# A narrower distance window for the attention heads of a fused attention and ternary-FFN layer

**Trace summary.** The page is one execution under the profiler, slowest core; times in us unless marked ns, Lnnn a source line. Parts: engine busy times, 40 slices in busy tenths (PEclk is TensorE's granted clock), DMA queues, the critical chain, the costliest instruction groups (busy, mean ns, idle before and its releaser), DMA issues.

```text
span 2286.9 us, 22644 instructions; the slowest of 8 cores (2244.1 to 2286.9 us)
## 1 busy us (share of the span) xinstructions
PE 1450.0 (63%) x5304; PEld 511.1 (22%) x5304; DVE 1008.7 (44%) x1639; ACT 755.4 (33%) x1150; POOL 164.0 (7%) x276
## 2 busy tenths in 40 slices
PE   0004444557757576766558644549999999519998
PEld 0001111111211121211112111114444444204443
DVE  3005767464477764257765221105555555501110
ACT  0762222356644457775465510011222111000000
POOL 2000111100011110001110000000000000000000
PEclk9997666655656575667576767769999999859999
DMA  5764655332334553436450069991010110195971
GB/s 168 239 205 151 181 166 168 122 115 90 115 94 144 156 154 118 124 110 172 117 155 6 18 125 143 155 234 34 37 47 38 43 41 38 53 234 134 153 143 56
DMA packets 277124, 274.25 MB, mean 120 GB/s; under 512 B 208258, under 2 KB 224770, under 8 KB 276996
## 3 DMA queue, kind: packets, MB, share of 16 engines
q1 hardware_dynamic: 252164, 188.90, 36.5%
q0 software_dynamic: 20224, 67.12, 7.8%
q10 hardware_dynamic: 4608, 16.78, 3.4%
HBM read 155.32 MB, written 67.11 MB: 97 GB/s over the span
## 4 chain that ended last, share of the span: by engine, by line
PE 42%; DVE 22%; DMA 15%; ACT 9%; issue 7%; SPq 3%; DVEq 1%; POOL 0%; ACTq 0%; POOLq 0%
PE pb L920 9%; PE pb L831 9%; PE pb L809 8%; DVE fa L529 7%; DMA s_acc<-fa 6%; ACT ba L583 6%; PE pb L448 5%; PE pb L503 4%; DMA fa<-w_gate 3%; DVE ba L770 3%; SPq L189 2%; PE pb L570 2%; DVE ba L732 2%; DVE ba L730 2%; DVE ba L735 2%
## 5 line engine op out<-in xcount | busy, mean ns | idle before, releaser
L583 ACT ACTIVATE ba<-pb,fa 128x512 bf16<-128x512 f32 (+2 forms) x522 | 339.0, 649 | 213.7 <-PE pb L570 171.3
L503 PE MATMUL pb<-ba 128*65 128x512 bf16 x502 | 230.6, 553 | 158.3 <-DVE ba L597 115.2
L759 PE MATMUL pb<-ba 128*128 128x512 bf16 x256 | 92.2, 525 | 295.2 <-DVE ba L360 170.7
L920 PE MATMUL pb<-ba 128*128 128x512 bf16 x992 | 222.9, 383 | 73.2 <-DMA ba<-s_md 73.2
L529 DVE RECIPROCAL fa<-fa 1x512 f32<-1x512 f32 x64 | 213.8, 3341 | 50.0 <-ACT fa L524 44.7
L809 PE MATMUL pb<-ba 128*128 128x512 bf16 x896 | 216.4, 382 | 17.8 <-DVE fa L795 17.8
L831 PE MATMUL pb<-ba 128*128 128x512 bf16 x896 | 215.8, 381 | 15.8 <-DMA ba<-s_mu 15.8
L570 PE MATMUL pb<-ba 64*128 64x512 bf16 (+2 forms) x502 | 136.3, 509 | 125.4 <-DVE ba L544 124.3
L819 ACT ACTIVATE fa<-pb,fa 128x512 f32<-128x512 f32 x128 | 88.0, 687 | 356.3 <-PE pb L813 356.3
L841 DVE SCALAR_TENSOR_TENSOR fa<-pb,fa 128x512 f32<-128x512 f32 x128 | 96.1, 751 | 150.9 <-PE pb L835 150.6
L920 PEld LDWEIGHTS pb<-ba 128*128 128x128 bf16 x992 | 97.7, 99 | 193.3 <-issue 78.6
(11 more groups left out here) (101 smaller groups left out, 1289.7 us busy)
## 6 DMA issues: line engine op xcount, KB each, us to landing
fa<-w_gate SPq DMA_DIRECT2D x64, 512.0 KB, 4.5
fa<-w_up SPq DMA_DIRECT2D x64, 512.0 KB, 3.8
fa<-w_down SPq DMA_DIRECT2D x64, 512.0 KB, 4.0
fa<-x SPq DMA_DIRECT2D x32, 512.0 KB, 5.6
s_n<-ba POOLq DMA_DIRECT2D x32, 512.0 KB, 2.9
fa<-w_in SPq DMA_DIRECT2D x24, 512.0 KB, 5.6
s_mg<-ba POOLq DMA_DIRECT2D x32, 256.0 KB, 4.4
s_mu<-ba POOLq DMA_DIRECT2D x32, 256.0 KB, 4.2
```

The source lines that it names most:

```text
L503: g = B.op("tensor", lambda e, ob=B.P[obank], k=ki2, hh=h2, pb=pbuf2, f1=first, l1=lastk: e.matmul(ob[0:65, :], v_sb[:, 1040 * k + 65 * hh ...
L583: eg.append(B.op("scalar", lambda e, b=Sb, q=qg0, g0=gw, a=wlo, c=col, pb=pbuf, jj=j: e.activation(out=pb[:, q - 512 * jj:q - 512 * jj + g ...
L759: B.em("tensor", lambda e, b=Pb, cc=c, t=ts_, hh=half: e.matmul(b[:], xn_fm[cc][:, 128 * t:128 * t + 128], wv_sb[:, 1024 * cc + 512 * hh:1 ...
L920: B.em("tensor", lambda e, b=Pb, cc=c, lt=tl, hh=half, nf=n2f: e.matmul(b[:], nf[cc][:, 128 * lt:128 * lt + 128], md[cc][:, 512 * hh:512 * ...
```

**Timings so far.**

| | us |
|---|---|
| time, median of 2 | 2303.72 (2296.97 to 2310.47) |
| the profiled execution | 2288.42 |
| its span (slowest core) | 2286.9 |
| normalization and V (first Q and K at 418.8) | 0 to about 419 |
| attention | about 419 to 1345 |
| out-projection, transposes | about 1345 to 1547 |
| gate and up, down | about 1547 to 2287 |

**Computes.**

```python
xn = layernorm(x)
x + attention(xn) + ffn(xn)

# attention: 16 heads of 64, causal, ALiBi
scores = einsum('bhqd,bhkd->bhqk', q, k) / sqrt(64)
scores = scores + slope[h] * (key_pos - query_pos)   # -inf where key_pos > query_pos
out = softmax(scores) @ v ; out @ w_out + b_out      # slope[h] = 2 ** (-(h + 1) / 2)

# ffn: activations rounded to 8 bits by token, weights to {-1, 0, 1} times their mean magnitude
gate = silu(bitlinear(xn, w_gate)); up = bitlinear(xn, w_up)     # 1024 -> 4096
return bitlinear(gate * up, w_down)                              # 4096 -> 1024
```

**Modification.** The window of each head shrinks from `127 + 45/slope` to `127 + 25/slope` keys. Keys beyond it are left out of the softmax.

```diff
-WTH = [127.0 + 45.0 / s for s in SLOPES]
+WTH = [127.0 + 25.0 / s for s in SLOPES]
```

**Predicted.** The prediction had three engines (ScalarE, TensorE, VectorE) taking turns in pacing the attention. It took 22 us for removed steps less 7 us for moved chunks, about 15 us off, giving 2289 us, range 2272 to 2306 us.

**After the run.** The edit saved 0.84% of the run time.

| | before | after |
|---|---|---|
| time, median | 2300.1 us (20 runs) | 2284.55 us (21 runs) |
| ratio, with its 95% interval | | 0.9916 (0.9892 to 0.9939) |
| the profiled execution, slowest core's span | 2286.9 us | 2281.2 us |
| mean span of the 8 cores in that execution | 2259.6 us | 2248.4 us |

The kernel is 0.8% faster. 0.9916 of 2300.1 us is 19 us less; the interval goes from 14 to 25 us. The ratios, and the mean spans in the next paragraph, leave out executions in which one die was disturbed; the medians don't.

The account below looks back on a forecast made before the run.

Parts of the forecast that it names:

- 22 us if all of them lie on the chain: Attention: the 28 removed steps, ten pairs at 1.56 us and eight singles at 0.78 us, save 22 us if all on the chain.
- Little but an earlier start: Much of attention head pairs 2 and 3: where VectorE paces, a removed step brings little but an earlier start; no separate size.
- 7 us given back: Attention: 8 quantization chunks moving from head pairs 1-4 into 6-7 cost up to 18 us, mostly matched; 7 us net was deducted.
- The way to the other side: Attention: moved chunks fall on the chain in pairs 6-7, removed steps lay in VectorE's shadow: 18 us added, about 2315 us.
- The stages behind only start earlier: Out-projection, gate and up, and down, behind the attention: they start earlier and their length doesn't change.

**Why the prediction was right.**

**The cause of the outcome.** Leaving out 28 of 502 attention steps shortened the attention by 12.4 us (913.0 to 900.6 us), and the kernel got faster by 14 to 25 us. The steps were on the chain of waits: with no quantization piece in the attention (all of them done behind it) the same change took 22.8 us off (801.3 to 778.5 us). The pieces that ride along (the FFN weights' quantization, issued beside the attention's steps) took 10.4 us of it back: what the 131 of them add to the attention is 913.0 - 801.3 = 111.7 us before and 900.6 - 778.5 = 122.1 us after. 9.4 of these 10.4 us came without any step removed, when only the pieces stood in the halves in which the change puts them (913.0 to 922.4 us); from there the 28 steps were worth 21.8 us (922.4 to 900.6 us). Which property of the order costs it stays open (below). TensorE's granted clock isn't it: the change took 19.1 us of TensorE's busy time with the pieces and 16.9 us without.

**The time.** 2289 us was forecast from a time before of 2303.7 us, 15 us off; measured were 2284.55 us, against 2300.1 us, with a ratio that says 19 us (14 to 25). The attention's 12.4 us is 0.54%, a little under the interval's lower end of 0.61%. The traces are of one execution each; over all executions that the ratio uses, the mean span of the eight cores fell by 18 us (2265.2 to 2247.4), so a single pair of traces falls short of the kernel's gain, and where the other 5 us lie stays open. The forecast started from a time before that was 3.6 us high.

**"22 us if all of them lie on the chain", ten pairs at 1.56 us and eight single steps at 0.78 us.** The sum was right: 22.8 us without pieces. The split was miscounted: by the plans two positions lose both heads' steps and 24 steps go singly, 14 of them the only step of their position. As a single step was priced at half a pair, the sum doesn't notice (28 x 0.78), and that it came out is partly luck: a position with one head took 1.1 us in the trace, and some of the removed ones stood where TensorE waited for reciprocals anyway. By pair the price failed: without pieces the 12 steps of pair 4 gave 6.5 us instead of 9.4, the three single steps of pair 5 gave 5.4 us instead of 2.3, and with three steps fewer pair 2 got 1.3 us longer. In the last block of pair 4, 8 steps gave 4.7 us instead of 6.2, because TensorE then waited 4.37 us instead of 2.12 us at its start for the products behind the reciprocals.

**"Little but an earlier start" in pairs 2 and 3, where VectorE paces.** Right for a kernel in which the pieces stay: with the steps removed and every half of a pair issuing as many pieces as before, pair 2 went from 102.6 to 102.9 us and pair 3 from 118.3 to 118.4 us. The reason holds for pair 3 alone: without pieces its 7 steps were worth 5.3 us, while pair 2 gained nothing from its 3 steps even then. In pair 3 VectorE was busy for 90 of 118 us, 20 roundings of 2.22 us and 8 reciprocals of 3.34 us among it, while the reciprocals waited behind roundings. In the changed kernel these pairs did get shorter (by 5.3 and 3.8 us), because pieces left them: with all steps kept and only the pieces moved they got 4.5 and 3.3 us shorter.

**7 us given back, the net of 8 pieces that move from pairs 1 to 4 into pairs 6 and 7.** This is the term that was mis-sized: 10.4 us. Its mechanism was only half right. Pairs 6 and 7 did grow, by 7.2 us, where 8 pieces arrived. But undoing the move gives nothing back. When the pieces were held in their halves the attention was 905.4 us (spread evenly) or 903.9 us (at the end of the half), not shorter than the 900.6 us of the changed kernel. Moving them in the kernel with all its steps did cost 9.4 us (913.0 to 922.4 us, kernel ratio 1.0051). So the two effects don't add: the 28 steps were worth 7.6 us (9.1 with the other spacing) with the pieces in their old halves, and 21.8 us with them in their new ones. In all four kernels other than that of before (changed, moved alone, held in either way) the pieces cost 121 to 127 us, and before they cost 111.7 us. Fewer steps to run beside are not a sufficient reason: in the new halves the pieces cost 121.1 us with all steps and 122.1 us without the 28. The kernel before seems to have a favourable fit of pieces and positions, which any of the edits loses; each of these attention lengths is from one execution. The order matters by kind as well as by place: the move swaps magnitude sums on ScalarE for roundings on VectorE between pairs 4 and 5, and these two grew by 6.2 and 3.5 us when the pieces alone were moved. Why the order of before is 10 us cheaper wasn't found.

**The way to the other side, 2315 us, if the moved pieces fell on the chain and the steps lay in VectorE's shadow.** Its two halves exist: 9.4 us were added by the move alone, and pair 3 lay in the shadow. It failed because pairs 1, 4 and 5 let 11.3 us of the steps through even with the pieces held in their halves (they do 47 of the 64 magnitude sums on ScalarE and 15 of the 65 roundings on VectorE, which may be why), and because the moved pieces freed pairs 1 to 3 (9 us with all steps kept).

**"The stages behind only start earlier."** Right on average: the mean span of the cores fell by 11.2 us with an attention shorter by 12.4 us in the same two executions.

**What to carry to other kernels.**

Work that is issued per loop iteration of something else changes place and cost when the loop gets shorter: count the host loop's iterations before and after, list which kind of the riding work lands in which part, and ask in each part which engine it shares with the loop. The worth of removed work by itself (22.8 us here) and its worth in company (7.6 to 21.8 us) are different numbers, and here the second depended on where the company stood. Price a removal by the chain of a long stretch, and don't trust that price in single blocks: here pairs got from 2.3 times the price down to slightly longer.

**What the runs showed of the hardware.**

- The granted clock hardly matters in far steps. At the low level (1.2 GHz, 0.61 us for the two score matmuls) a position of two heads takes TensorE 1.53 us without a wait; at the high one (2.4 GHz, 0.39 us) TensorE waits 0.65 us for an exponential and the position takes 1.56 us. ScalarE ran through both (21 exponentials in 16.29 us, 1.55 us a position). In pairs 1 to 7 of core 4 the mean clock was 0.59 to 0.76 of full speed.
- Hiding is worth much more than it costs: done behind the attention, the 131 pieces made the kernel 310 us longer (2303.61 to 2613.71 us) although the attention got 111.7 us shorter. By themselves they took 422 to 439 us on the eight cores, of which ScalarE and VectorE were busy for 223 us; in the attention they cost 112.
- The out-projection, the same in every run and under the large transposes, took from 97.9 to 156.3 us on the eight cores of one execution of the changed kernel, and from 103.4 to 152.4 us before. The slowest core of both executions (core 7) is one with a long one, 152.4 and 154.0 us, so one execution's slowest span says little on a change of 12 us; the length of the attention says more: its cores agree within 4 us in these two executions, though only within 12 and 9 us in the two with the steps gone and the pieces held.
